# Filler transposes in two groups ahead of the expert tiles, and new instruction sequences for the attention stage

### Which function is being tuned?

```python
x = x + attn(layernorm(x))   # 16 heads of 16, ALiBi and causal mask, then Wo
x = x + xattn(layernorm(x))  # 4 experts chosen by token id, weights are ctx_2048[e]:
#   g = silu(h @ ctx[e].T); u = h @ ctx[e].T; y = (g * u) @ ctx[e]
x = x + ffn(layernorm(x))    # 64 experts, top 8 of a softmax over the gate's logits:
#   h = silu(x @ w13[e, :128].T) * (x @ w13[e, 128:].T); out += c[:, e] * (h @ w2[e].T)
```

### Which lines change?

The 84 filler transposes become 78, released as before, and 18 more that wait for the scatters of the very last block of tokens. The tables of positions of the first stage are set anew: AT, LAST, BEHIND and HEADS get other values, and FIRST, empty before, gets 31. The semaphores and the computation stay the same.

```diff
--- before.py
+++ after.py
@@ -70,37 +70,41 @@
 
 NB_AHEAD = 4
 AT = {
-    "ln1_0": -20, "n1_0": -18.5, "ln1_1": -19, "n1_1": -18, "tx": -17.75, "q": -14, "k": -13, "v": -3, "to0": 8, "to1": 11.75, "to2": 15.5,
-    "to3": 19, "tao_0": 19.25, "wo_0": 20.25, "ln2_0": 22, "n2_0": 22, "tx2_0": 23.25, "za_0": 24.25, "zb_0": 25.25, "a_0": 25.5, "ta_0": 27,
-    "ya_0": 28.25, "yb_0": 29, "ln3_0": 29, "n3_0": 30, "tx3_0": 31.25, "lg_0": 31.5, "top_0": 32, "pick_0": 34, "cum_0": 33.75,
-    "slot_0": 34.25, "scatter_0": 38, "tao_1": 21.25, "wo_1": 23.25, "ln2_1": 23.5, "n2_1": 23.25, "tx2_1": 25, "za_1": 26.25, "zb_1": 27.25,
-    "a_1": 27.75, "ta_1": 29, "ya_1": 30.25, "yb_1": 31, "ln3_1": 31.25, "n3_1": 32.25, "tx3_1": 33, "lg_1": 34.25, "top_1": 34.75,
-    "pick_1": 35.75, "cum_1": 36, "slot_1": 36.25, "scatter_1": 41.75,
+    "ln1_0": -20.5, "n1_0": -18, "ln1_1": -19.75, "n1_1": -17, "tx": -16.75, "q": -14.75, "k": -13.25, "v": -3, "to0": 7.75, "to1": 11.75,
+    "to2": 15.75, "to3": 18, "tao_0": 19.25, "wo_0": 19.75, "ln2_0": 20.75, "n2_0": 21.5, "tx2_0": 23.25, "za_0": 24.25, "zb_0": 25.25,
+    "a_0": 26.5, "ta_0": 27, "ya_0": 28, "yb_0": 29, "ln3_0": 29.25, "n3_0": 30.5, "tx3_0": 31.25, "lg_0": 31.5, "top_0": 32, "pick_0": 33.25,
+    "cum_0": 33.5, "slot_0": 34.25, "scatter_0": 38, "tao_1": 22.25, "wo_1": 23.25, "ln2_1": 24.25, "n2_1": 23.75, "tx2_1": 25, "za_1": 26.25,
+    "zb_1": 27, "a_1": 28.25, "ta_1": 28.75, "ya_1": 30, "yb_1": 30.75, "ln3_1": 31, "n3_1": 32.25, "tx3_1": 32.75, "lg_1": 34.25,
+    "top_1": 34.75, "pick_1": 36, "cum_1": 36, "slot_1": 36.25, "scatter_1": 41.5,
 }
 LAST = {
-    "n2_0": 23, "tx2_0": 25.75, "za_0": 30.5, "zb_0": 41.5, "a_0": 44.5, "ta_0": 45.25, "ya_0": 46.75, "yb_0": 65.75, "ln3_0": 65.75,
-    "n3_0": 69.5, "tx3_0": 73.5, "lg_0": 78.5, "top_0": 80.75, "pick_0": 88, "cum_0": 99.75, "slot_0": 89.25, "scatter_0": 88.5,
-    "tao_1": 19.5, "wo_1": 23.75, "ln2_1": 24, "n2_1": 28, "tx2_1": 38.5, "za_1": 44.25, "zb_1": 45.75, "a_1": 46.5, "ta_1": 52.5,
-    "ya_1": 65.75, "yb_1": 71.25, "ln3_1": 76.5, "n3_1": 82.25, "tx3_1": 89.25, "lg_1": 109, "top_1": 93, "pick_1": 103.5, "cum_1": 111,
-    "slot_1": 120, "scatter_1": 117.5, "n1_0": -20.25, "wo_0": 20.5, "ln2_0": 23.25, "tao_0": 19.25, "to1": 13.75, "ln1_0": -22.75,
-    "to0": 11.75, "to2": 15.5, "tx": -17.75, "q": -14.25, "to3": 18.5, "ln1_1": -18.5,
+    "n2_0": 26.5, "tx2_0": 37.5, "za_0": 41.75, "zb_0": 51.75, "a_0": 58.75, "ta_0": 65.5, "ya_0": 66.25, "yb_0": 86.75, "ln3_0": 87,
+    "n3_0": 94.5, "tx3_0": 106.25, "lg_0": 121.5, "top_0": 107.5, "pick_0": 128.5, "cum_0": 153, "slot_0": 128.75, "scatter_0": 119,
+    "tao_1": 19, "wo_1": 23, "ln2_1": 23.25, "n2_1": 39, "tx2_1": 50, "za_1": 59, "zb_1": 65, "a_1": 66.25, "ta_1": 70, "ya_1": 90.25,
+    "yb_1": 95.25, "ln3_1": 100.25, "n3_1": 118, "tx3_1": 130.5, "lg_1": 155.25, "top_1": 135, "pick_1": 144, "cum_1": 161.75, "slot_1": 155,
+    "scatter_1": 165.75, "n1_0": -20.75, "wo_0": 21.25, "ln2_0": 23.25, "tao_0": 18.75, "to1": 13.25, "ln1_0": -24.5, "to0": 11.75,
+    "to2": 15.75, "tx": -17.75, "q": -14.25, "to3": 18.75, "ln1_1": -18.5, "n1_1": -17.75,
+}
+FIRST = {
+    "scatter_0": 36.5, "scatter_1": 42.25, "q": -15.5, "n2_0": 21.25, "slot_0": 34, "k": -12.75, "pick_0": 33.25, "ln1_0": -19.75, "lg_0": 32,
+    "a_0": 25.75, "to3": 18.5, "n3_0": 29.75, "ln1_1": -19, "n2_1": 22.75, "v": -1.5, "zb_0": 25.75, "n1_1": -18.25, "pick_1": 35.5,
+    "cum_1": 35.5, "slot_1": 35.5, "ln2_1": 23.5, "top_0": 32.25, "to1": 11, "n3_1": 32, "ta_0": 27, "n1_0": -18.75, "yb_0": 28.5,
+    "ya_0": 27.75, "a_1": 27.75, "to2": 15.75,
+}
+HEADS = {
+    "scores": 0.9, "weigh": 4.9, "heads_out": 5.4, "turned": 1, "turned_last": 0.4, "exps": 0.4, "exps_first": 1.2, "smax": 0.3,
+    "smax_first": 1.15,
 }
 BEHIND = {
     "pe": {},
-    "act": {"ta": -0.5, "top": -0.25, "zb": 0.5, "tao": -0.25, "tx": -0.25, "q": 0.25, "tx2": 0.25},
-    "dve": {"n2": 1, "v": 1.25, "a": 0.5, "ya": 0.75, "to0": -0.25, "ln1": -0.5, "za": 0.75, "k": 1, "top": -0.25, "to2": 0.5, "pick": -0.5, "ln2": -0.25, "to1": 0.25, "ta": 0.25},
+    "act": {"zb": 0.5, "tx": 0.25, "q": 0.75, "tx3": 0.25},
+    "dve": {"n2": 1, "v": 1.5, "a": 0.25, "ya": 1, "za": 0.75, "k": 0.5, "top": -0.25, "pick": -0.25, "ln2": -0.25, "to1": 0.75, "ta": 0.25, "ln3": 0.25, "yb": 0.5, "zb": 0.25, "n3": 0.25},
     "pool": {},
 }
-FIRST = {
-}
-HEADS = {
-    "scores": 0.8, "weigh": 4.9, "heads_out": 6, "turned": 0.4, "turned_last": 0.1, "exps": 0.3, "exps_first": 0.8, "smax": 0.3,
-    "smax_first": 0.8,
-}
 PAIRWISE = 2
 
 SPIN = {(0, "tx"): 24, (0, "q"): 14, (B - 1, "tx2_0"): 12, (B - 1, "ta_0"): 8, (B - 1, "ta_1"): 8, (B - 1, "tx3_0"): 4, (B - 1, "tx3_1"): 10}
-SPIN_ROWS = 84
+SPIN_ROWS, SPIN_LOADS = 78, 18
 
 ROWS = ("tx", "tao", "tx2", "ta", "tx3")
 SPLIT = ("tx2", "ta")
@@ -879,6 +883,8 @@
 
             pe.wait_ge(s_scat[NT - 2], TOPK * 16)
             spin(SPIN_ROWS)
+            pe.wait_ge(s_scat[NT - 1], TOPK * 16)
+            spin(SPIN_LOADS)
             static_rows(0)
             for t in range(TILES):
                 n, i = divmod(t, CHAINS)
```

### What does the profiler show before the change?

The page is one execution under the profiler, slowest core; times in us unless marked ns, Lnnn a source line. Parts: engine busy times, 40 slices in busy tenths (PEclk is TensorE's granted clock), DMA queues, the critical chain, the costliest instruction groups (busy, mean ns, idle before and its releaser), DMA issues.

```text
span 442.0 us, 8483 instructions
## 1 busy us (share of the span) xinstructions
PE 358.6 (81%) x2523; PEld 291.0 (66%) x2523; DVE 264.1 (60%) x1189; ACT 181.1 (41%) x595; POOL 189.2 (43%) x230
## 2 busy tenths in 40 slices
PE   5766977887878868868933899999999999997385
PEld 5543455665656646546723799999998899985263
DVE  2485554779667886785768455655554444443195
ACT  0336477345464565441120034444444444444051
POOL 2470020102167127627737436566565566555000
PEclk9968599999899999988985989999999999999598
DMA  7999500000013402309953479999999999961794
GB/s 227 401 361 349 171 0 1 1 1 3 13 64 114 157 13 92 99 13 380 411 236 112 132 218 332 319 313 320 318 308 299 302 308 281 296 224 39 276 423 159
DMA packets 47948, 89.38 MB, mean 202 GB/s; under 512 B 7303, under 2 KB 30362, under 8 KB 46880
## 3 DMA queue, kind: packets, MB, share of 16 engines
q1 hardware_dynamic: 40416, 71.52, 48.3%
q0 software_dynamic: 7488, 17.33, 10.7%
HBM read 61.55 MB, written 30.93 MB: 209 GB/s over the span
## 4 chain that ended last, share of the span: by engine, by line
PE 45%; DMA 14%; issue 11%; DVE 11%; POOL 9%; ACT 8%; SPq 1%; POOLq 0%; ACTq 0%; DVEq 0%
PE ps L865 12%; DMA picks_dram<-OB,IS 8%; PE ps L758 7%; PE ps L875 6%; POOL slots_dram L545 6%; DMA G<-picks_dram 5%; PE ps L789 4%; ACT PR L605 4%; PE ps L735 3%; DVE ps L1074 3%; PE ps L781 3%; PE ps L851 3%; PE ps L764 2%; POOL picks_dram L563 2%; PE ps L810 1%
## 5 line engine op out<-in xcount | busy, mean ns | idle before, releaser
L563 POOL DMA_INDIRECT picks_dram<-OB,IS x92 | 90.5, 984 | 70.4 <-ACT OB L662 43.3
L545 POOL DMA_INDIRECT slots_dram<-RW,IX x64 | 63.2, 987 | 35.6 <-DVE IX L1060 17.9
L1152 DVE TENSOR_TENSOR HT<-ps,SG 128x128 f32<-128x128 f32 x92 | 26.7, 290 | 66.6 <-ACT SG L654 66.6
L605 ACT ACTIVATE PR<-ps,MN 128x128 f32<-128x128 f32 (+1 forms) x128 | 46.3, 424 | 47.3 <-DVE MN L1074 47.1
L789 PE MATMUL ps<-C,PR 128*128 128x128 f32 x192 | 36.7, 304 | 29.5 <-ACT PR L605 29.3
L758 PE MATMUL ps<-CS,XS 128*128 128x512 f32 x192 | 51.3, 406 | 1.6 <-issue 1.6
L789 PEld LDWEIGHTS ps<-C,PR 128*128 128x128 f32 x192 | 23.1, 151 | 42.8 <-ACT PR L605 40.3
L514 POOL TENSOR_SCALAR VE<-MV 128x1 f32<-128x1 f32 x24 | 5.8, 241 | 104.3 <-DVE MV L947 104.3
L865 PE MATMUL ps<-XRT,WB 128*128 128x128 f32 x360 | 47.7, 275 | 0.3 <-DVE XRT L1135 0.3
L1074 DVE CUSTOM_DVE_ANT_0 ps<-ps,NB 128x128 f32<-128x128 f32 (+1 forms) x128 | 42.3, 382 | 9.2 <-PE ps L781 9.1
L1135 DVE COPY XRT<-ps 128x256 f32<-128x256 f32 x92 | 38.7, 420 | 14.4 <-PE ps L851 12.9
(11 more groups left out here) (152 smaller groups left out, 654.9 us busy)
## 6 DMA issues: line engine op xcount, KB each, us to landing
WB<-in_w_all SPq DMA_DIRECT2D x45, 384.0 KB, 5.1
XR<-slots_dram SPq DMA_DIRECT2D x92, 136.0 KB, 3.9
WA<-in_w_all SPq DMA_DIRECT2D x27, 384.0 KB, 5.0
slots_dram<-ZERO SPq DMA_DIRECT2D x1, 8704.0 KB, 36.5
G<-picks_dram SPq DMA_DIRECT2D x8, 1024.0 KB, 13.3
WE<-in_w_all SPq DMA_DIRECT2D x12, 384.0 KB, 5.0
WL<-in_w_all SPq DMA_DIRECT2D x8, 384.0 KB, 10.3
picks_dram<-OB,IS POOLq DMA_INDIRECT x92
```

The lines of the kernel that those rows point to most:

```text
L545: pool.indirect_dma_start(out=slots_dram, out_offset=bass.IndirectOffsetOnAxis(ap=IX[:, t, k:k + 1].bitcast(U32), axis=0), in_=RW[:, t, :] ...
L563: pool.indirect_dma_start(out=picks_dram, out_offset=bass.IndirectOffsetOnAxis(ap=IS[:, i:i + 1].bitcast(U32), axis=0), in_=OB[:, i, :], i ...
L605: act.activation(PR[:, n % 2, lo:hi], ps[:, n % GO, lo:hi], ACT.Exp, bias=MN[:, n % 4, c:c + 1], scale=-1.0).then_inc(s_ex, 1)
```

### How fast was the old version?

| what | value |
|---|---|
| median of 3 runs | 441.6 us (439.84 to 442.12) |
| profiled execution, its time | 444.23 us |
| profiled execution, its span | 442.0 us |
| mean granted clock of TensorE | 0.926 |
| TensorE matmul busy | 358.6 us (81%) |
| VectorE busy | 264.1 us (60%) |
| ScalarE busy | 181.1 us (41%) |
| GpSimd busy | 189.2 us (43%) |

### Did it help?

Run time went down by 0.89%.

The changed kernel takes 437.44 us (436.41 to 439.29), the kernel before 441.01 us in the runs beside it: 3.6 us faster, ratio 0.9911 with a 95% interval of 0.9884 to 0.9938. The prediction was 438.9 us, with faster as its likeliest case.

A forecast was written before the change was run, and what follows sets the result against it. It took a transfer chain (last scatter, first rows) as the bound before the expert tiles, TensorE behind it, and GpSimd scatters in the attention tail. 441.6 - 1.6 (filler) - 1.1 (sequences) = 438.9 us, range 434.5 to 442.8.

The forecast's parts named there:

- likeliest case: Whole kernel: faster, chance 0.55, against same 0.31 and slower 0.14.
- The filler's mechanism: Before the expert tiles: TensorE idles 1.59 us, clock 0.50 slows first products by 1.4 us; 18 later transposes fill it.
- Its size, 1.6 us: Before the expert tiles: 1.7 us from the slow start, less at most 0.1 us delay, gives 1.6 us gain.
- a delay of 0.1 us at most: Before the expert tiles: 18 transposes after the last scatter take 2.3 us, ending near 252.9, where the rows arrive.
- The sum: Whole kernel: 441.6 less 1.6 us for the filler and 1.1 us for the sequences gives 438.9 us.
- 1.1 us for the sequences: Attention stage: new order changes small waits among TensorE, VectorE and ScalarE; gain 1.1 us, an estimate with wide range.
- the earlier copy of the head outputs: Attention stage: this copy goes ahead of the last transposes' copy; no size of its own, within the sequences' 1.1 us.
- the last zb ahead of ta_0: Last sequence of the attention stage: the last zb goes before ta_0; no own size, within the sequences' 1.1 us.
- The prediction's way to the other side: Attention stage: TensorE waits 0.3 us more in each of 16 head groups, adding 4.8 us: 444.8 us; slower 0.14.
- The tail: End of the attention stage: set by the last scatters, 16 in a row on GpSimd, which don't shrink.

### Why was the prediction right in size, and where its reasons failed?

The forecast was 438.9 us from 441.6, a gain of 2.7 us, and 3.6 us were measured (437.4 us beside 441.0; ratio 0.9911, interval 0.9884 to 0.9938). The main cause of that outcome is in two parts, which overlap in the traces. The new filler alone made the kernel 2.5 us faster (438.55 us, ratio 0.9951, 0.9917 to 0.9985), the new sequences alone 2.2 us (438.78 us, ratio 0.9938, 0.9895 to 0.9981). And much of the largest effect of the new sequences, a lead of 7.5 us early in the attention stage, was thrown away inside them: with the last two scatters of sequence 0 put back ahead of a norm on GpSimd, and nothing else changed, the kernel took 432.75 us, 4.7 us less.

- **The filler's mechanism held.** The prediction read a gap of 1.59 us ahead of the first tiles, a clock of 0.50 behind it, and slow first products (2.05 and 1.45 us in place of 1.06), and took the second group of transposes to fill the gap. After the change the clock stayed at 1.00 there, and the same products took 1.13 and 1.06 us. Splitting 84 transposes into 72 and 12, which leaves gaps of 0.5 and 0.7 us only, gave 439.1 us beside 441.3 (ratio 0.9968, 0.9937 to 1.0) with full clock; 12 more transposes elsewhere, with a gap of 1.4 us and the half clock left in place, gave 440.9 us beside 441.0 (ratio 0.998, 0.9943 to 1.0017). The mechanism is thus seen in the traces, and the times agree with it, but these two intervals overlap.
- **Its size, 1.6 us, lies in what was measured, but one term of it failed.** Alone the filler measured 2.5 us, with an interval from 0.7 to 3.7 us. The failed term is "a delay of 0.1 us at most" by the extra transposes: in the changed kernel they ended late and the first products came 0.7 us later behind the row loads than before. The estimate took 0.128 us for each from a run of 84 that began with 2.8 us at half clock; the 96 took 13.30 us, with 5.4 us at half clock (granted clock 0.50 from 239.6 to about 245 us). With the filler alone they had 3.1 us at half clock, took 12.32 us and overran nothing. With 12 in place of 18, and 5.3 us at half clock, the products came 3.3 us behind the row loads instead of 3.9. The dip that the filler cures is also not there in each execution: with gaps of 1.59, 1.41 and 1.60 us, two traces show a half clock and one doesn't.
- **The sum added what overlaps.** The prediction took 1.6 us for the filler and 1.1 us for the sequences as if they were independent. With the new sequences and the old filler the 84 transposes took 11.49 us in place of 10.74, so the gap was 0.91 us and the clock behind it full: in that trace the sequences took the same dip away. Alone the two gave 2.5 and 2.2 us, together 3.6. The times would allow a plain sum too (0.5% and 0.6% alone, 0.9% together, each within about 0.3 to 0.4%), so the overlap rests on the traces.
- **The sequences' reasons were guesses, and the decisive one was missed.** The prediction named the earlier copy of the head outputs, "ahead of the last transposes' copy", and the last zb ahead of ta_0; neither was tested, and what the first one passes in ScalarE's list is the copy for the first head of the next group. What the trace shows first is VectorE: before, a bias row stood between the softmax steps of the first two heads and took 2.11 us, against 0.53 us alone, while GpSimd subtracted, and TensorE idled 1.72 us for the second head. The new order does the two heads first, and the second group of heads starts 12.0 us after the first and not 13.8. Moving the query projection back left it at 12.2 us, so it was not that, though TensorE's timeline made it look so. The two heads' order was not tried alone, so its share is argued from the traces. The Trainium skill, SBUF — State Buffer, Who interferes with whom, says that a VectorE instruction with two SBUF inputs contends with a GpSimd instruction that reads SBUF; by that rule the bias row, which reads two, and not the softmax step, which takes one input from PSUM, would be held up, and the trace agrees (2.11 us, ending 0.4 us behind the subtraction; the softmax steps kept their 0.29 and 0.46 us).
- **Where the early lead went.** At the seventh of 16 groups of heads the changed kernel was 7.5 us ahead, at the 13th 4.7 us, at the 16th 0.4 us. Most of what was lost before the 13th is no fault of the order: the granted clock was 0.50 from 102 to 108 us and from 120 to 122 us, and the same kernel with 12 in place of 18 transposes ahead of the tiles, whose lists are the same there and whose clock was 0.72 and 1.00 in these stretches, was still 6.7 us ahead at the 13th. The step in the 13th is in the lists. The one for GpSimd put the last two scatters of sequence 0 behind a norm of sequence 1 that comes 9 us later. They then shared the transfer engines with four weight loads, the last one landed 6.0 us behind its issue, VectorE waited 2.79 us for the buffer, and TensorE idled 4.03 us, with a clock of 0.50 behind it. With the two scatters ahead of the norm VectorE waited for none, TensorE idled 1.49 us, 5.7 us of the lead were still there at the 16th group, and the time fell from 437.4 to 432.75 us (ratio to the kernel before 0.9821, 0.9754 to 0.9889). The prediction's way to the other side, an order that makes TensorE wait, was thus real, in one place instead of in every group of heads.
- **The same hold in the old sequences cost little:** VectorE waited 0.92 us and the kernel took 442.4 us beside 441.2 (ratio 1.0024, 0.9991 to 1.0056). There the last scatter landed 4.6 us behind its issue instead of 6.0, and VectorE came to the buffer 0.4 us later behind that issue. So the hold was not dear in itself; it became so in the order that was faster around it.
- **The tail was read rightly.** From the 16th group of heads to the first filler transpose it took 60.0 us before and 59.5 us after: the scatters set it, 16 in a row, and the new order for the last sequence moved it little.

What stays open is how the gain of the sequences alone is made up. Their lead at the last group of heads is 0.9 us in the one trace, and the rest is seen behind it: 1.7 us less to the fifth group of products, with no half clock, and 2.6 us less in the gathering. The gathering goes with an instruction fetch: it took 24.6 to 26.2 us in the three traces in which the last fetch of queue q8 lay inside it, and 23.1 to 23.7 us in the eight others. Transposes added and taken away moved the fetch and the gathering together. But the kernel in which only this was changed took 440.9 us beside 441.0 (ratio 0.998, 0.9943 to 1.0017), so its share in the measured gain is not shown, and by that interval is at most 2.5 us.

### What carries over to other kernels?

In a kernel of fixed instruction lists, follow one stage marker (here the start of each group of heads) through both traces: the ends may differ by 0.4 us where the middle differs by 7.5 us, and the step at which the lead goes points to the culprit. Read the granted clock of that step in more than one trace before you blame the order: here 2.8 us of the lead went before the step that was at fault, and 2 us of them with stretches at half clock that another execution of the same lists did not have. Where an engine that only issues transfers shares its list with norms, check what each transfer stands behind, and who may not reuse a buffer until it has landed. Size a filler by when the data come and by how long its start runs at half clock, not by one time for each instruction, and don't add the gains of two changes that cure the same gap.

### What did the runs show of the hardware that was not expected?

- An indirect scatter that goes out while four 384 KB loads are under way landed 4.6 to 7.0 us behind its issue (five traces); with the queues free it took 2.4 to 2.5 us.
- Behind a full-clock stretch, gaps of 1.59 and 1.41 us ahead of the rows were followed by a granted clock of 0.50, one of 1.60 us by 1.00; gaps there of 0.9 us and less were followed by 1.00 each time. The filler ahead of them began with 2.8 to 5.4 us at half clock, by the execution, and took 12.3 to 13.3 us for the same 96 transposes.
- Instruction fetches show as single packets of the queues q8 and q14 among the data. The fetch of q8 that lay in the gathering took 1.0 us of one transfer engine (6.3% of 16 engines in one microsecond), yet the last of eight gathered blocks came up to 1.5 us later than in traces without it. The Trainium skill, Runtime: NRT & Kernel Launch, Instruction fetch mechanics, says that each engine's sequencer drives a transfer queue of its own for its instructions and fetches ahead while it executes. The traces agree in that 12 transposes more or 30 fewer, somewhere else in TensorE's list, moved the fetch, from 419 to 404 us and from 395 to 411 us.
